# Subtracting softmax maxima from the diagonal score blocks on GpSimd instead of adding them on TensorE

**Trace summary.** How to read it: one execution, slowest core, us unless ns; L and a number is a source line. 1 busy time by engine, 2 the same in 40 slices (tenths; PEclk the granted TensorE clock), 3 DMA queues, 4 the chain that set the end, 5 groups by cost and what they waited for, 6 DMA issues and landing times. The chain is left out here.

```text
span 436.5 us, 8952 instructions
## 1 busy us (share of the span) xinstructions
PE 328.9 (75%) x2564; PEld 190.6 (44%) x2564; DVE 326.0 (75%) x922; ACT 207.1 (47%) x349; POOL 159.0 (36%) x132
## 2 busy tenths in 40 slices
PE   3436868979799899867876989687778998979501
PEld 1334534544455455434343556343444555534200
DVE  4717986878588677899887787898979789973463
ACT  2441007445467375546462667364544554648311
POOL 9572636326535452525241524343333001001121
PEclk9757687889899899999896899998888999969955
DMA  7976989997979889687775788786656581000000
GB/s 165 235 170 147 180 313 199 254 195 147 161 157 215 146 170 164 167 148 163 127 155 117 134 182 174 150 159 143 106 144 124 69 147 22 5 5 0 26 0 24
DMA packets 32289, 60.10 MB, mean 138 GB/s; under 512 B 7615, under 2 KB 16191, under 8 KB 29119
## 3 DMA queue, kind: packets, MB, share of 16 engines
q1 hardware_dynamic: 28440, 45.80, 49.0%
q10 hardware_dynamic: 3808, 13.83, 17.0%
HBM read 32.54 MB, written 26.21 MB: 135 GB/s over the span
## 5 line engine op out<-in xcount | busy, mean ns | idle before, releaser
L1009 DVE CUSTOM_DVE_ANT_0 R_sb<-SB,fixed 128x512 f32<-128x512 f32 x256 | 167.7, 687 | 54.1 <-PE SB L443 17.0
L636 ACT ACTIVATE PT<-ST 128x512 f32<-128x512 f32 x248 | 142.9, 599 | 125.9 <-PE ST L467 85.6
L438 PE MATMUL SB<-Kp,Qst 128*128 128x128 bf16 x256 | 59.9, 234 | 31.1 <-DVE mx L1009 30.1
L461 PE MATMUL ST<-id_sb,R_sb 128*128 128x128 f32 x248 | 75.0, 302 | 8.2 <-DMA Qst<-mrows 6.8
L478 PE MATMUL CB<-PT,Vst 128*32 128x512 f32 x512 | 74.4, 655 | 0.2 <-ACT PT L636 0.2
L462 PE MATMUL ST<-Qst,ones 128*128 128x128 bf16 x248 | 56.9, 229 | 0.0
L443 PE MATMUL SB<-Kst,Qst 128*128 128x384 bf16 (+2 forms) x192 | 56.7, 298 | 0.0
L440 PE MATMUL SB<-Kst,Qst 128*128 128x128 bf16 (+2 forms) x192 | 54.8, 286 | 0.0
L464 PE MATMUL ST<-Qst,Kst 128*128 128x384 bf16 (+2 forms) x186 | 54.0, 290 | 0.0
L467 PE MATMUL ST<-Qst,Kst 128*128 128x128 bf16 (+2 forms) x186 | 53.6, 288 | 0.0
L994 DVE TENSOR_TENSOR fixed<-EB,fix_sb 128x512 f32<-128x512 f32 x64 | 44.0, 688 | 12.0 <-PE EB L426 6.9
(11 more groups left out here) (148 smaller groups left out, 473.0 us busy)
## 6 DMA issues: line engine op xcount, KB each, us to landing
stacked<-parts SPq DMA_DIRECT2D x56, 192.0 KB, 3.6
stacked<-parts SPq DMA_DIRECT2D x56, 128.0 KB, 2.1
Kst<-stacked SPq DMA_DIRECT2D x16, 384.0 KB
Kst<-stacked ACTq DMA_DIRECT2D x16, 384.0 KB
Qst<-stacked SPq DMA_DIRECT2D x16, 384.0 KB
Qst<-stacked ACTq DMA_DIRECT2D x16, 384.0 KB
stacked<-parts SPq DMA_DIRECT2D x56, 64.0 KB, 1.6
Kp<-stacked SPq DMA_DIRECT2D x16, 192.0 KB
```

The costliest lines, as they stand in the source:

```text
L438: s = mm(bank[:, 0:P], Qst[:, g, j, 0, tile], Kp[:, g % 2, j, tile], start=True, stop=True)
L461: mm(bank[:, tile], scored(g % 2, GH * t + j, P), id_sb[:, :], start=True, stop=False, is_transpose=True)
L636: nc.scalar.activation(PT[:, t % 2, j, :], turned_bank(b, c, 4 * t + j)[:, :], ACT.Exp).then_inc(exp_ready, 1)
L1009: v.tensor_tensor_reduce(out=scored(g % 2, i), in0=score_bank(i)[:, :], in1=fixed(j), scale=1.0, scalar=NEG, op0=ALU.add, op1=ALU.max, acc ...
```

**Timings so far.**

| what | value |
|---|---|
| time, median of 3 runs | 442.87 us (437.65 to 445.08) |
| profiled execution | 438.43 us, span 436.5 us |
| TensorE busy | 328.9 us, 75% |
| VectorE busy | 326.0 us, 75% |
| ScalarE busy | 207.1 us, 47% |
| GpSimd busy | 159.0 us, 36% |
| L461, the transpose of the diagonal block | x248, mean 302 ns |
| L462, the product with ones | x248, mean 229 ns |
| window 130 to 200 us | TensorE busy 61.30, VectorE 54.41, GpSimd 31.22 of 70 us |
| window 330 to 400 us | TensorE busy 61.69, VectorE 55.03, GpSimd 4.75 of 70 us |
| L1009 (VectorE) in 130 to 200 us | 34.41 us in 106 records |
| L1009 (VectorE) in 330 to 400 us | 31.39 us in 96 records |
| first transposed tile (L461) | starts at 67.14 us |

**Computes.**

```python
scores = einsum('bhqd,bhkd->bhqk', q, k) * SCALE
esc = einsum('bhqd,bhkd->bhqk', eq, ek) * SCALE * exp(-0.1 * abs(pos_q - pos_k))
attn = softmax(scores + 0.5 * esc, axis=-1)      # needs the maximum of each row
ctx = einsum('bhqk,bhkd->bhqd', attn, mixed)     # mixed: values and a rotated copy
```

**Modification.** The product with `ones3`, its memset, its load and the waits for them go. GpSimd gets a new function, `lower`, which waits until the four tiles of a block are summed and subtracts their maxima from the four diagonal blocks in `R_sb`, in place. TensorE waits for it ahead of the first tile of each block.

```diff
-        ones3 = sb("ones3", [P, P], bf16)
+        r_lowered = sem("r_lowered")
...
-            sp.dma_start(ones3[MAX_ROWS, :], ones_row[0:MP, 0:P // 2].bitcast(bf16)).then_inc(ones_set, 16)
...
                 bank = turned_bank(b, c, k)
-                mm(bank[:, tile], scored(g % 2, GH * t + j, P), id_sb[:, :], start=True, stop=False, is_transpose=True)
-                s = mm(bank[:, tile], ones3[:, :], Qst[:, g, j, 0, tile], start=False, stop=True)
+                if j == 0:
+                    hold(pe, r_lowered, 16 * b + (4 * c + t + 1))
+                s = mm(bank[:, tile], scored(g % 2, GH * t + j, P), id_sb[:, :], start=True, stop=True, is_transpose=True)
...
-            pool.memset(ones3[:, :], 0.0).then_inc(const_set, 1)
...
+            def lower(b, c, t):
+                g = c % NG
+                hold_apart(pool, r_ready, 64 * b + (16 * c + 4 * t + 4))
+                sums = R_all[:, g % 2, :, 2 * t * P:(2 * t + 2) * P].rearrange("p e (s n) -> p s e n", s=2)
+                top = mx[:, g % 2, :].rearrange("p (s e t) -> p s e t", s=2, e=2)[:, :, :, t]
+                nc.gpsimd.tensor_tensor(sums, sums, top.unsqueeze(3).broadcast_to([P, 2, 2, P]), ALU.subtract)\
+                    .then_inc(r_lowered, 1)
...
             mix(0, 0)
             mix(0, 1)
+            for t in range(3):
+                lower(0, 0, t)
...
                         if not first:
                             ending(b - 1, 4 * c + j)
+                        if j == 0:
+                            lower(b, c, 3)
+                        elif not (last and c == NG - 1):
+                            lower(b, c + 1, j - 1)
                         if j == 0:
                             place_values(b, c)
```

More of the change, by code:

```diff
@@ L361, in _ @@
             sp.wait_ge(early_stored[0], 16 * STORES)
-            sp.wait_ge(const_set, 7)
+            sp.wait_ge(const_set, 6)
             load_plain(sp, 0, 0)
@@ L368, in _ @@
                     store_part(sp, parts_early[k], 0, k, part, (1,), early_stored[1])
-            sp.wait_ge(const_set, 13)
-            sp.dma_start(ones3[MAX_ROWS, :], ones_row[0:MP, 0:P // 2].bitcast(bf16)).then_inc(ones_set, 16)
+            sp.wait_ge(const_set, 12)
             for g in range(1, NG):
@@ L561, in _ @@
                     if (t, j) == (3, 3):
-                        pe.wait_ge(ones_set, 16 * NG)
+                        pe.wait_ge(ones_set, 16 * (NG - 1))
                     if j == 3:
@@ L699, in _ @@
             cast_mid(0, 3)
-            act.wait_ge(const_set, 13)
+            act.wait_ge(const_set, 12)
             act.wait_ge(early_stored[1], 16 * STORES)
@@ L843, in _ @@
             pool.wait_ge(ones_first, 16)
-            pool.wait_ge(ones_set, 16 * NG)
+            pool.wait_ge(ones_set, 16 * (NG - 1))
             mix(0, 0)
             mix(0, 1)
+            for t in range(3):
+                lower(0, 0, t)
             pool.wait_ge(v_mixed, 5)
```

**Estimate beforehand.** TensorE and VectorE were taken to bound the kernel in turn. From 442.87 us, a 6 us TensorE saving, with nothing charged for VectorE or the new wait, gave 437 us, range 428 to 446.

**Outcome.** The kernel now needs 2.8% more time.

The changed kernel takes 450.57 us (448.74 to 451.65, 4 runs), beside 440.44 us for the kernel before on the same chip (437.65 to 445.08, 4 runs): a ratio of 1.0285, with a 95% interval of 1.0247 to 1.0323. It is slower, and the time lies above the range that was given. Runs more than 1.5% above the fastest of their kernel count as slow: the ratios of this document leave them out, its medians do not, and the profiled run of the last experiment is one of them.

A forecast was written before the change was run, and what follows sets the result against it.

The forecast's parts named there:

- TensorE's saving: Removed product holds TensorE 0.06 us per tile, about 15 us over 248 tiles; 40%, 6 us, counted as gain.
- VectorE is charged nothing: Fused add and maximum took 0.33 us per record whether GpSimd was busy or nearly idle, so no VectorE cost.
- The size of the new work: On GpSimd, 64 added subtractions of 128x512 at about 1.0 us each, 64 us in all.
- The new wait of TensorE for GpSimd: Ahead of TensorE's transposes: sums complete over a step earlier, GpSimd 36% busy, so the wait should not be felt.
- The strongest way to the other side: GpSimd's splits reach stores late; 16 steps lose 0.8 us each beyond the gain, about 450 us; slower by over 2%: 0.11.

The follow-up runs named there:

- the last experiment: Against the kernel with all four subtractions behind the split, they wait later still in groups 0 and 3; 441.95 us, ratio 0.9989 to the kernel before.

**Why the prediction was wrong.**

The main cause of the slower time is a collision that the prediction priced at nothing. GpSimd's 1.05 us subtractions stop most kinds of VectorE operation whose operands all lie in SBUF, and the change put them where VectorE has such operations: the last subtraction of a group is released by the same maximum as the four small operations that split the group's maxima. Those four went from 14.6 to 26.1 us, and VectorE's busy time from 326.0 to 341.4 us. With the four subtractions of a group moved behind the split and clear of two later places where VectorE works from SBUF to SBUF, all of GpSimd's work was still there and the ratio to the kernel before was 0.9989 (0.9921 to 1.0057) in place of 1.0285. With the four released together with the split, about 1 us earlier than behind it, the time went from 443.91 to 460.68 us. How the added VectorE time became kernel time was seen in part: TensorE's waits for maxima rose from 24.6 to 30.1 us, the first transposed tile started at 73.61 in place of 67.14 us, and the mean granted TensorE clock of the profiled run was 0.862 of full speed, where it was 0.879 before and 0.886 with TensorE's saving alone.

Point by point:

- **VectorE is charged nothing: this is the step that failed.** The prediction argued that the fused add and maximum took the same 0.33 us per record whether GpSimd was busy or nearly idle. That is so, and it stayed so: 0.33 us is the mean over two kinds of record, the operation itself (687 ns before and after) and the reading of its accumulator (83 ns in both). But this operation reads the scores from PSUM, and only one operand from SBUF. It stands for the operations like it, not for those that work from SBUF to SBUF. The trace of before had those as well. One line's summary there (least, median and largest ns of one) shows an addition of two SBUF tensors, with 691 ns at the least and 2386 at the most:

```profile
L1122 DVE TENSOR_TENSOR x<-x,xb x4: 691/1538/2386, 227.1 to 429.1; 128x512 f32<-128x512 f32 x4
```

  Two of its four instances, of 2.38 and 2.39 us, met one of GpSimd's own operations; the first started 0.55 us into one of 2.39 us. A spread like that within one shape, on an engine that shows it as busy, was the sign to ask what else was running.
- **The Trainium skill bears on this.** Its page "SBUF — State Buffer", section "SBUF: two separate sides", says that VectorE and GpSimd share one pair of SBUF ports, taken as an exclusive lock: a GpSimd operation and a VectorE operation in a mode that uses both ports, or one with two SBUF inputs if the GpSimd operation reads SBUF, shut each other out, and the one that comes second waits for the whole of the first. The traces agree: a 128x16 operation that takes 0.17 us alone took 1.01 us and ended 0.03 us after the subtraction that it met. The fused add and maximum, with one input in PSUM, kept its 687 ns. In one point the measurement differs, and it decides: under a GpSimd power of 128x4 numbers, which took 1.04 us, the split's operations kept their 0.18 to 0.19 us, so not every operation of GpSimd is waited for.
- **The size of the new work: right.** 64 subtractions of about 1.0 us were expected, 64 us in all; they took 1057 ns each and 67.4 us.
- **TensorE's saving: the mechanism right, the size too large.** The product held TensorE for 0.06 us, as reckoned, and with the saving alone, without the subtractions, TensorE's busy time fell by 14.3 us, near the 15 expected. Of these, 40% or 6 us were expected to reach the end, a share for which no row was given. The kernel with the saving alone was 3.1 us faster (435.68 beside 438.79 us); beside the subtractions the saving was worth nothing measurable, since with the product put back the ratio was 1.0262 (1.0192 to 1.0331) against 1.0285.
- **The new wait of TensorE for GpSimd: nearly right.** It was expected not to be felt, and ended last once between 60 and 410 us, for 2.7 us.
- **The strongest way to the other side: its time met by luck, its mechanism not borne out.** It was a GpSimd that comes late to its own splits and stores, at about 450 us. The time was 450.57 us, but the kernels in which GpSimd ran the subtractions later were the faster ones, down to a ratio of 0.9989. A number that fits is not yet a cause.

How much of the loss each collision has was not taken apart further, but the traces show that the first step has a good part of it. There three operations of the split were caught, and took 2.91 us, about 2.3 us more than with 0.2 us for each. The DMA of the maxima was issued at 65.58 us, behind loads that ScalarE's queue had issued at 64.25 us, and TensorE waited 3.6 us for it. In the kernel before, it was issued at 62.33 us, ahead of the same loads (65.04 us). In every kernel whose first split was caught the first transposed tile started between 72.90 and 74.50 us, in every other between 67.10 and 67.64 us. The second group's split began 3.5 us later than before (81.89 and 78.39 us), of 10.4 us by which the span grew. That the order of the DMAs is what makes 2.3 us into more was not tried by itself, nor was what the lower granted clock adds.

**What to carry to other kernels.**

Before elementwise work goes to an idle GpSimd, look at what VectorE does in the same microseconds: here the two that read one operand from PSUM ran on, and most of those from SBUF to SBUF stood still until GpSimd's was done, however small they were. Don't release both by the same event; let GpSimd start where VectorE turns to PSUM. A collision early in a chain can cost more than its own length: here the first one also put a DMA behind others. To see it in a profile, compare the least and the largest duration of one shape on VectorE, since a stopped operation is shown as busy, not as idle.

**What the runs showed of the hardware.**

- Which VectorE forms were caught by the 128x512 subtraction: a fused two-tensor operation (128x16, 0.17 to 1.01 us), a cast to bf16 (128x32, 0.18 to 0.97 us), a tensor subtraction with two SBUF inputs (128x32, 0.19 to 0.98 us), and a normalisation by scalars (four of 128x128, 1.12 to 4.00 us). Not caught were the fused add and maximum with one input in PSUM (687 ns throughout) and the diagonal's multiplication with one input in PSUM (688 and 687 ns).
- Not every operation from SBUF to SBUF is caught. The batch-norm statistics had a mean of 280 ns before and after, and with the last subtraction moved behind the split four of them, 128x128 each, ran in 0.87 us, all but the last 0.14 us of it under one subtraction:

```profile
184.64 1.05 POOL L790 TENSOR_TENSOR R_sb<-R_sb,mx 128x512 f32<-128x512 f32 x1
...
184.96 0.87 DVE L1081 BATCH_NORM_STATS2 st<-x 128x6 f32<-128x128 f32 x4
```

- Nor does every GpSimd operation catch them. Under a power of 128x4 numbers, which lasts about as long as a subtraction, all four operations of the split kept their time in the changed kernel (timelines of GpSimd and of VectorE):

```profile
238.97 1.04 POOL L805 TENSOR_TENSOR rstd<-ve,neghalf 128x4 f32<-128x4 f32 x1
...
239.05 0.18 DVE L1035 TENSOR_SCALAR mparts<-mx 128x32 bf16<-128x32 f32 x1
239.27 0.18 DVE L1037 SCALAR_TENSOR_TENSOR mneg<-mx,mparts 128x16 f32<-128x16 f32 x1
239.48 0.18 DVE L1040 CAST mparts<-mneg 128x32 bf16<-128x32 f32 x1
239.70 0.19 DVE L1042 TENSOR_TENSOR mparts<-mneg,mparts 128x32 bf16<-128x32 f32 x1
```

- Several caught operations in a row don't add up behind one subtraction: each lets one through and the next subtraction of the row catches the next operation, so that three operations of 0.2 us took 2.91 us in the first step (0.96, 0.97 and 0.98).
- GpSimd itself was hardly slowed: its subtraction had a mean of 1057 ns in the changed kernel and 1050 ns where nothing was caught. By the Trainium skill, "GPSIMD Engine Reference", section "2.1 Instruction dispatch", a GpSimd operation with two inputs needs about 2.5 cycles for an element; at the 1.2 GHz of that page this makes an estimate of 1067 ns for 512 elements, and the trace agrees with its 1057.
